# One order of work over the whole program, and query and key terms by way of DRAM, in a kernel of four cross-attention layers

### What does this kernel compute?

```python
# layer 0
q = hidden_state @ Wq + bq
k = encoder_hidden_state @ Wk + bk
v = encoder_hidden_state @ Wv + bv
...
attn = softmax(einsum('bkgld,bksd->bkgls', q, k) * scale + mask)
out = einsum('bkgls,bksd->bkgld', attn, v) ... @ Wo + bo
return layernorm(out + hidden_state) * gamma + beta
# layers 1 and 2
h = jnp.concatenate([x, latents], axis=1)
q = (latents @ q_w + q_b).reshape(b, k_len, NH, DH)
kv = (h @ kv_w + kv_b).reshape(b, p + k_len, NH, DH, 2)
...
out = rmsnorm(attn_out @ out_w + out_b + residual, postnorm_w)
out = gelu(out @ mlp_w1 + mlp_b1) @ mlp_w2 + mlp_b2
return out + residual
# layer 3
x = layer_norm(hidden_states, ln1_w, ln1_b)
... attention over the context, + residual
y = gelu(layer_norm(hidden, ln2_w, ln2_b) @ fc_w + fc_b) @ proj_w + proj_b
return residual + y
```

### Which lines change?

One list of steps is made for the whole program. A step's place is its sequence number, less how far its stage runs ahead, plus (its table time + 8) / 65; the list is sorted by it, and every engine takes its own steps from it. Table times can now be under 0 or over 57, and then a step stands among those of a neighbouring turn. All table values are new. The steps q.store and k.store are added: each of the three terms of queries and of keys is stored to DRAM when it is ready. The step "load" waits for the stack as before and for the stores, and reads whole rows of all heads from DRAM (3 transfers for the queries, 6 for the keys). The next sequence's splitting steps wait for the stores, where they waited for the loads. The head order is the natural one again, so the reordering of the weights' columns and the reordered biases go away. All transfers stay on the queue of SyncE.

```diff
+Q_RUNS = ((0, 3), (3, 2), (5, 1))
...
+TABLE = (0, 1, 1, 2)
...
-    "A ctx":          (  0.08,  -6.08,   2.33),
-    "A q.term":       ( 14.95,  14.09,  20.65),
-    "A k.l":          ( 11.60,  19.50,  11.60),
-    "A load":         ( 28.95,  22.46,  29.68),
-    "S score":        (  1.40,  -0.99,   0.92),
-    "S neg.load":     ( 44.77,  29.84,  30.57),
-    "O st":           (  2.40,   3.03,   4.71),
-    "O values":       (  6.38,   8.69,   7.76),
-    "M again":        ( -3.02,   2.84,  -2.52),
-    "M back":         (  2.34,   1.75,   5.17),
-    "M mlp1":         ( 24.82,  20.31,  20.03),
-    "M store":        ( 18.45,  33.27,  35.31),
...
+    "A q.store":       ( 19.439,  14.456,  16.824),
+    "A k.store":       (  8.780,  15.874,  19.919),
+    "A ctx":           (-25.500, -15.340,   3.499),
+    "A q.term":        ( 15.859,  14.430,  20.890),
+    "A k.l":           ( 10.863,  16.949,  15.237),
+    "A load":          ( 32.252,  19.736,  25.793),
+    "S score":         ( -0.071,  -0.793,   2.486),
+    "S neg.load":      ( 33.157,  31.284,  48.863),
+    "O st":            ( -2.514,   3.057,   5.329),
+    "O values":        (  4.333,   8.013,  13.724),
+    "M again":         (-11.901,   2.435, -32.627),
+    "M back":          (  0.740,   1.003,   4.598),
+    "M mlp1":          ( 34.531,  20.000,  23.029),
+    "M store":         ( 33.291,  77.040,  31.694),
...
+    repeat("A", "q.store", NTERM)
...
+    repeat("A", "k.store", NTERM)
...
+PERIOD, OFFSET = (65.0, 65.0, 65.0), 8.0
+
+
+def whole_order():
+
+    steps = []
+    for k in range(len(LAYERS) * B):
+        s = Seq(0, 0, k)
+        period = PERIOD[TABLE[s.cfg.n]]
+        for at, i, stage, unit, n in timetable(s.cfg):
+            steps.append((k - AHEAD[stage] + (at + OFFSET) / period, stage, i, unit, s, n))
+    for cfg in LAYERS:
+        for k in (-2, 0, 1):
+            for at, i, stage, unit, n in weight_steps(cfg, k):
+                steps.append((cfg.n * B + k + (at + OFFSET) / PERIOD[TABLE[cfg.n]], stage, i, unit, Seq(cfg.n, 0, 0), n))
+    return [(stage, unit, s, n) for _, stage, _, unit, s, n in sorted(steps, key=lambda e: e[:3])]
...
+        q_dram = [nc.dram_tensor(f"q_terms{c.n}", (B, NTERM, c.dh, c.heads, S), BF16, kind="Internal").ap()
+                  for c in LAYERS]
...
-            def turn(layer, j, k):
-                steps = []
-                for stage, ahead in AHEAD.items():
-                    s = Seq(layer, j, k + ahead)
-                    if s.cfg is not None:
-                        steps += [(step, s) for step in timetable(s.cfg) if step[2] == stage]
-                if isinstance(j, int):
-                    for cfg in LAYERS:
-                        steps += [(step, Seq(cfg.n, 0, 0)) for step in weight_steps(cfg, layer * B + k - cfg.n * B)]
-                for (_, _, stage, unit, n), s in sorted(steps, key=lambda e: e[0][:3]):
-                    if (stage, unit) in does:
-                        does[stage, unit](s, n)
-
-            for k in range(-2, NL * B + 1):
-                turn(0, 0, k)
-
+            for stage, unit, s, n in order:
+                if (stage, unit) in does:
+                    does[stage, unit](s, n)
+
+        order = whole_order()
...
-                    pe.wait_ge(mask_row_loaded[s.par], after(mask_row_loaded[s.par], s, ALL))
-                    pe.wait_ge(q_loaded[s.par], after(q_loaded[s.par], s, ALL))
-                    pe.wait_ge(k_loaded[s.par], after(k_loaded[s.par], s, ALL))
+                    pe.wait_ge(stack_loaded[s.par], after(stack_loaded[s.par], s, ALL))
...
-                    act.wait_ge(k_loaded[b.par], after(k_loaded[b.par], b, ALL))
+                act.wait_ge(k_written, after(k_written, s))
...
-                        dve.wait_ge(q_loaded[b.par], after(q_loaded[b.par], b, ALL))
+                    dve.wait_ge(q_written, after(q_written, s))
...
+            def queries_store(s, t):
+
+                cfg = s.cfg
+                dst = of(q_dram[cfg.n], s)[t].rearrange("d h s -> h d s")
+                which = (q_h, q_m, q_l)[t]
+                sp.wait_ge(which, after(which, s, ALL))
+                per = P // cfg.dh
+                for c in range(DC):
+                    sp.dma_start(dst[c * per:(c + 1) * per], q_term[:, t, c, :]).then_inc(q_written, 16)
+
+            def keys_store(s, t):
+
+                cfg = s.cfg
+                dst = of(k_dram[cfg.n], s)[t].rearrange("d h s -> h d s")
+                which = (k_h, k_m, k_l)[t]
+                sp.wait_ge(which, after(which, s, ALL))
+                per = cfg.kp // cfg.dh
+                for c in range(cfg.kc):
+                    sp.dma_start(dst[c * per:(c + 1) * per], k_term[0:cfg.kp, t, c, 0:cfg.keys]).then_inc(k_written, 16)
...
                 src = which[s.index():s.index() + 1, at:at + cfg.keys] if isinstance(s.j, int) else \
                     which[bass.ds(s.index(), 1), at:at + cfg.keys]
                 sp.dma_start(stack_k(s)[MASK_ROW:MASK_ROW + 1, :, :],
-                             src.unsqueeze(1).to_broadcast([1, cfg.kvheads, cfg.keys])).then_inc(mask_row_loaded[s.par], 16)
+                             src.unsqueeze(1).to_broadcast([1, cfg.kvheads, cfg.keys])).then_inc(loaded, 16)
+                sp.wait_ge(q_written, after(q_written, s, ALL))
                 dh = cfg.dh
-                sp.wait_ge(q_l, after(q_l, s, ALL))
-                for i, term in enumerate(Q_TERMS):
-                    sp.dma_start(stack_q(s)[dh * i:dh * (i + 1), :, :].rearrange("d (g c) q -> d g c q", c=DC),
-                                 q_term[:, term, :, :]).then_inc(q_loaded[s.par], 16)
-                sp.wait_ge(k_l, after(k_l, s, ALL))
+                terms = of(q_dram[cfg.n], s).rearrange("t d h s -> (t d) (h s)")
+                for first, n in Q_RUNS:
+                    sp.dma_start(stack_q(s)[dh * first:dh * (first + n), :, :].rearrange("p h s -> p (h s)"),
+                                 terms[0:n * dh, :]).then_inc(loaded, 16)
+                sp.wait_ge(k_written, after(k_written, s, ALL))
+                terms = of(k_dram[cfg.n], s).rearrange("t d h s -> (t d) (h s)")
                 for i, term in enumerate(K_TERMS):
-                    sp.dma_start(stack_k(s)[dh * i:dh * (i + 1), :, :].rearrange("d (g c) k -> d g c k", c=cfg.kc),
-                                 k_term[0:cfg.kp, term, 0:cfg.kc, 0:cfg.keys]).then_inc(k_loaded[s.par], 16)
+                    sp.dma_start(stack_k(s)[dh * i:dh * (i + 1), :, :].rearrange("p h s -> p (h s)"),
+                                 terms[dh * term:dh * (term + 1), :]).then_inc(loaded, 16)
```

More of the change, by code:

```diff
@@ L82, in __init__ @@
         self.norm_steps = 15 if norm == "ln" else 16
+        self.stack_dmas = len(Q_RUNS) + len(K_TERMS) + 1
         self.a_use = {name: i for i, name in enumerate(
@@ L89, in __init__ @@
                      M0: self.ot_uses + 2 + (6 if mlp else 0)}
-        self.q_per, self.k_per = P // self.dh, self.kp // self.dh
         self.width = {"q": D, "k": self.kvw, "v": self.kvw, "o": D}
@@ L94, in __init__ @@
             self.width.update(w1=FF, w2=D)
[L96 to L107, removed]
 S0, T0, O0, A0, M0 = 0, 2, 4, 5, 6
@@ L135 @@
 TIMES = {
-    "A tokens":       (  1.24,  -0.61,   3.31),
-    "A ctx":          (  0.08,  -6.08,   2.33),
[L138 to L149, removed]
-    "A q.term":       ( 14.95,  14.09,  20.65),
[L151 to L156, removed]
@@ L157 @@
-    "A k.r":          (  7.10,  17.63,   9.88),
-    "A k.m":          (  7.57,  22.10,  11.98),
-    "A k.l":          ( 11.60,  19.50,  11.60),
-    "A load":         ( 28.95,  22.46,  29.68),
-    "A ctx v":        ( 32.40,  27.58,  35.13),
-    "A ctx v.act":    ( 36.84,  39.57,  35.02),
-    "S score":        (  1.40,  -0.99,   0.92),
[L164 to L167, removed]
@@ L179 @@
-    "M divide.turn":  ( -1.05,  -5.25,  -2.36),
-    "M divide.turn+": (  0.27,   0.47,   0.60),
-    "M divide":       ( -7.25,  -4.14,  -3.15),
-    "M back":         (  2.34,   1.75,   5.17),
[L183 to L194, removed]
-    "M mlp1":         ( 24.82,  20.31,  20.03),
[L196 to L200, removed]
@@ L201 @@
-    "M mlp2+":        (  1.34,   0.62,   0.49),
-    "M mlp2.out":     ( 30.81,  34.00,  33.11),
-    "M store":        ( 18.45,  33.27,  35.31),
-    "M gamma":        ( 18.81,  18.92,  17.36),
-    "M beta":         ( 21.46,  25.55,  18.77),
+    "A tokens":        (  4.050,   3.029,   4.709),
+    "A ctx":           (-25.500, -15.340,   3.499),
+    "A ctx.hi":        (  2.078,   2.308,   4.825),
+    "A ctx.lo":        (  3.312,  -0.483,   4.411),
+    "A ctx k":         (  4.563,   4.412,   7.311),
@@ new lines @@
+    "A ctx k.act":     (  2.792,   5.977,   8.723),
+    "A norm":          (  1.205,  10.857,   5.695),
+    "A norm+":         (  0.077,   0.010,   0.379),
+    "A turn":          (  6.333,   7.046,  11.391),
+    "A turn.act":      (  7.494,   7.380,  12.189),
```

(122 more changed lines are left out.)

9 lines of the change are left out of this document (removed).

### Where does the old version spend its time?

One profiled execution on the slowest core, in us unless ns is written; L12 is line 12 of the kernel. 1 busy time (PEld: TensorE's weight loads), 2 busy tenths in 40 slices (PEclk: granted clock), 3 DMA queues, 4 the chain that ended last, 5 costly groups with the idle time before them and its releaser, 6 DMA issues. The chain is left out here.

```text
span 1544.7 us, 25959 instructions
## 1 busy us (share of the span) xinstructions
PE 1170.7 (76%) x9520; PEld 883.8 (57%) x9520; DVE 908.1 (59%) x2609; ACT 556.7 (36%) x1090; POOL 449.7 (29%) x443
## 2 busy tenths in 40 slices
PE   1356655546766999999999989999898867878775
PEld 1233433334443767777667767677676656666555
DVE  1467766667646756556655666565665565566432
ACT  5012222112213554444544445544445333333321
POOL 2001111111101622332423443223333353333332
PEclk9976666666658988989888998988988877788887
DMA  3331223343155324444225552244522232333200
GB/s 50 50 54 32 39 39 43 51 70 48 23 76 97 67 42 66 69 71 57 57 47 76 105 85 43 48 61 70 90 27 45 58 90 45 49 49 53 37 15 21
DMA packets 102278, 85.58 MB, mean 55 GB/s; under 512 B 28408, under 2 KB 96776, under 8 KB 102152
## 3 DMA queue, kind: packets, MB, share of 16 engines
q1 hardware_dynamic: 102152, 83.92, 33.8%
HBM read 31.96 MB, written 8.40 MB: 26 GB/s over the span
## 5 line engine op out<-in xcount | busy, mean ns | idle before, releaser
L1125 DVE TENSOR_REDUCE peak<-bank 128x1 f32<-128x320 f32 (+1 forms) x544 | 265.8, 498 | 158.8 <-PE bank L704 155.1
L704 PE MATMUL bank<-stacks 97*128 97x64 bf16 (+1 forms) x1280 | 213.5, 268 | 178.4 <-DMA stacks<-k_term 146.1
L704 PEld LDWEIGHTS bank<-stacks 97*128 97x128 bf16 x1280 | 89.1, 112 | 251.0 <-issue 182.5
L972 ACT ACTIVATE p_lat<-bank 128x512 f32<-128x512 f32 x256 | 148.2, 600 | 75.8 <-PE bank L737 72.5
L1347 POOL TENSOR_TENSOR h_t_lo<-h_full,h_t_hi 128x512 fp32r<-128x512 f32 x96 | 123.4, 1285 | 122.1 <-DVE h_t_hi L1224 122.1
L761 PE MATMUL bank<-p_ctx,va_ctx 128*32 128x256 f32 x1280 | 119.5, 450 | 44.0 <-DVE o_t L1162 36.7
L928 ACT ACTIVATE o_full<-bank,col 128x256 f32<-128x256 f32 x64 | 26.9, 472 | 344.2 <-PE bank L628 344.2
L597 PE MATMUL bank<-y_t_hi,w_hi 128*128 128x256 f32 x384 | 119.5, 311 | 7.2 <-POOL y_t_lo L1341 5.6
L737 PE MATMUL bank<-stacks 99*128 99x256 bf16 x512 | 110.5, 309 | 13.7 <-ACT p_lat L972 7.8
L597 PE MATMUL bank<-w_hi,h_t_hi 128*128 128x256 f32 x384 | 114.6, 298 | 2.3 <-POOL h_t_lo L1347 2.3
L1319 POOL TENSOR_TENSOR xb<-xr,row 128x256 f32<-128x256 f32 x64 | 46.7, 750 | 232.9 <-DMA xr<-in_x 232.9
(11 more groups left out here) (132 smaller groups left out, 3021.6 us busy)
## 6 DMA issues: line engine op xcount, KB each, us to landing
stacks<-q_term SPq DMA_DIRECT2D x192, 128.0 KB
stacks<-k_term SPq DMA_DIRECT2D x96, 160.0 KB
w_raw<-in_w SPq DMA_DIRECT2D x38, 256.0 KB, 3.7
x_in<-y_out SPq DMA_DIRECT2D x24, 256.0 KB, 2.9
xc<-x_in SPq DMA_DIRECT2D x24, 256.0 KB, 3.8
xr<-x_in SPq DMA_DIRECT2D x24, 256.0 KB, 3.3
c_raw<-in_ctx_t SPq DMA_DIRECT2D x32, 64.0 KB, 4.0
xc<-in_x SPq DMA_DIRECT2D x8, 256.0 KB, 7.9
```

The lines of the kernel that those rows point to most:

```text
L704: last = pe.matmul(tile(S0, n)[:, i * cfg.keys:(i + 1) * cfg.keys], stack_q(s)[0:KS, h0 + i, t * P:(t + 1) * P], stack_k(s)[0:KS, kv, :], ...
L972: act.activation(dst.rearrange("p a s -> p (a s)"), src, ACT.Exp).then_inc(exp_done, 1)
L1125: dve.tensor_reduce(peak[:, t, h0:h0 + cfg.spu], src, AX.X, ALU.max).then_inc(peak_done, 1)
```

### How fast was the old version?

| | before |
|---|---|
| time, median of 3 | 1540.33 us |
| profiled execution, its time | 1546.53 us |
| its span | 1544.7 us |
| granted TensorE clock, mean | 0.816 |
| TensorE matmul, busy | 1170.7 us (76%) |
| TensorE weight load, busy | 883.8 us (57%) |
| VectorE, busy | 908.1 us (59%) |
| ScalarE, busy | 556.7 us (36%) |
| GpSimd, busy | 449.7 us (29%) |
| DMA | 85.58 MB, mean 55 GB/s |

### What was expected?

It took the chain of hand-overs to set layer 0's time and TensorE to bound the latent layers. Sum: 40 + 12 + 8 = 60 us less, minus some 5 us for stores: 1540 - 55 = 1485 us, range 1415 to 1560.

### What happened to the run time?

The edit saved 7.5% of the run time.

The changed kernel takes 1428.06 us, median of 4 runs (1419.61 to 1441.92), against 1540.07 us before, 112 us less. The ratio is 0.9254, 95% interval 0.9177 to 0.933; it leaves out the slowest run (1441.92 us), which counts as a slow one because it lies over 1.5% above the fastest. That run is also the profiled one (span 1440.1 us, mean granted clock 0.842, where the other three had 0.839, 0.861 and 0.840).

The account below looks back on a forecast made before the run.

Parts of the forecast that it names:

- the mechanism in layer 0: Layer 0's stack loads: rows of 16 KB replace 512-byte pieces, so an estimated 7 us instead of 12 per sequence.
- the reading of the layers behind it: Latent layers: TensorE 91% busy at a granted clock of 0.90, so it bounds them; the change touches mostly layer 0.
- 12 us for all three: The three layers other than layer 0: a quarter of some 50 us of stack wait saved, 12 us.
- 48 us forecast: Layer 0: 40 us from faster stack loads plus 8 us from the context load's earlier place.
- a faster burst: Layer 0's stack loads: 7 us instead of 12 in each of 8 sequences, 8 x 5 = 40 us less.
- a context load that rises: Layer 0's context load: some 26 table units earlier, its wait off the chain only in part, 8 x 1 us less.
- the term that was mis-sized: Layers behind layer 0: 12 us less, a quarter of the 50 us of stack wait counted there.
- 50 of the 146.1 us: Waits for the stack: about 96 us in layer 0's 8 sequences, so some 50 us left for the other three layers.
- The stores, counted at 5 us: DMA queue: 20.9 MB of added stores fit beside the compute; some 5 us lost to stores ahead of loads.
- The other side's case: Per sequence, 2 us for loads behind stores, 1 us for TensorE's order: 1540 + 32 x 3 - 60 = 1576 us; slower 0.25.

### Why was the prediction wrong?

The forecast was 1485 us, 55 us less; 112 us less were measured. The direction was right, and so was the mechanism in layer 0. The step that failed is the reading of the layers behind it. The prediction took 91% busy at a clock of 0.90 as "TensorE bounds them", and so counted 12 us for all three, a quarter of the waits that it placed there. Layers 1 and 2 alone gave 38 us, the border to them 10 us and layer 3 another 8 to 9 us.

**The main cause.** Between the release of a stack (two sequences back) and the next scores lies a burst of transfers, and TensorE waits for it. The change makes that burst shorter, because the loads read rows of up to 16 KB in 9 transfers where 12 copies moved pieces of at most 640 bytes. Two runs show it from both sides. The kernel before with half of the copies left out, transfers and bytes alike, and nothing else of the change, took 1419.58 us (ratio 0.922). The changed kernel with the rows in DRAM broken into pieces of at most 640 bytes, in the same transfers and bytes, took 1509.19 us, so 81 of the 112 us hang on the long rows. With the way through DRAM alone, in the old order, the kernel took 1481.01 us (59 us); with the new order alone, copies direct, 1499.49 us (41 us). 59 + 41 = 100 us, near the 112 us of both together.

The profiled executions, stretch by stretch (us; a wait for the stack is one of TensorE for its terms or its peaks):

| | before | order alone | DRAM alone | both | both, short pieces | before, half of the copies |
|---|---|---|---|---|---|---|
| up to the first output of layer 0 | 139.6 | 142.6 | 130.6 | 140.7 | 146.5 | 117.2 |
| first to last output of layer 0 | 339.8 | 315.3 | 311.6 | 291.2 | 311.1 | 287.9 |
| from there to layer 1's first | 64.4 | 54.3 | 67.3 | 54.0 | 54.7 | 59.7 |
| layers 1 and 2 | 693.9 | 695.3 | 654.1 | 655.7 | 689.2 | 644.0 |
| layer 3 | 303.7 | 287.3 | 303.4 | 295.1 | 302.4 | 299.8 |
| waits for the stack, whole program | 146.1 | 147.3 | 97.1 | 103.6 | 149.3 | 41.5 |
| of it between layer 0's outputs | 73.1 | 49.1 | 45.3 | 31.4 | 44.0 | 22.8 |
| of it in layers 1 and 2 | 25.3 | 39.2 | 8.9 | 15.5 | 36.0 | none |
| clock in layers 1 and 2 | 0.89 | 0.90 | 0.94 | 0.93 | 0.90 | 0.95 |
| falls of the clock there (rows of 4 us) | 16 | 15 | 10 | 11 | 15 | 8 |

Each column is one execution. Executions of one kernel differ by some us in a stretch: with only the output's store moved, layers 1 and 2 took 688.9 us in place of 693.9.

**Layer 0: 48 us forecast, 48.6 us measured, and the agreement is luck.** The prediction took 12 us of wait per sequence down to 7 us by a faster burst (8 x 5 = 40 us) and gave the order 8 us, for a context load that rises. With the way through DRAM alone the layer's first to last output took 28 us less, with the order alone 25 us less, three times what was given to it. In this layer time follows the wait for the stack almost us for us: 28 us less of it with DRAM alone, 24 us less with the order alone, 50 us less with half of the copies, where the layer takes 52 us less. The burst was right in kind: from the first issue to the waiting score it fell from 17.6 to 11.8 us.

**Layers 1 and 2: the term that was mis-sized.** Their 38 us come by the way through DRAM (40 us with that alone, nothing with the order alone). The waits that the prediction counted there were even fewer than it thought: it placed 50 of the 146.1 us behind layer 0, and the trace has 8.7 us at the border, 25.3 us in layers 1 and 2 (some 2 us in each sequence) and none in layer 3. The waits got 10 us shorter, and the stretch 38 us. 13 of these are idle time and 25 us are the same matmuls at a clock of 0.93 for 0.89. In the sequences looked at the granted clock fell to 0.50 behind the wait, for 7 to 10 us. The busy time was itself partly a cost of the wait. Over the six kernels of the table a lower clock and more falls go with longer waits for the stack. That is a correlation, from one execution each: the clock was not changed by itself, and it still fell 8 times in the trace with half of the copies, where TensorE did not wait for the stack there at all. The Trainium skill, "TensorE: Matmul & The Clock Gate", section "HAM oscillation — how this bites in real kernels", describes a kernel whose waits for transfers drop the clock again at every tile. Here the traces agree in kind: TensorE was busy 5.25, 5.08 and 5.41 us of the 8 us in which three falls in a row began, and 7.5 of 8 us where the clock held.

**The border to layer 1 and layer 3, not in the sum.** The first output of layer 1 came 64 us after layer 0's last, and 54 us with the change; the order alone gives the same 54 us, the way through DRAM alone 67 us. Layer 3 gave 8 to 9 us. The order alone gives 16 us there and the way through DRAM nothing, so it is the order's too, as far as single executions can tell.

**The stores, counted at 5 us.** They add 21.4 MB to the queue (83.92 to 105.35 MB), and its packets took no longer for it: 33.8% of a span of 1544.7 us became 35.5% of 1440.1 us. In SyncE's queue only one wait for a store was found, of 1.1 us. The other side's case, 3 us more in each of 32 sequences, did not come about.

**What was expected of the experiments and failed.** That the loads of layer 0 were held by the output's store ahead of them in SyncE's queue, as the trace's largest SyncE wait said (158.6 us between 150 and 400 us), was wrong: with the store moved behind them the kernel took 1536.35 us (ratio 0.9983), since the stack comes free at almost the same time. Neither the order nor the way through DRAM carries the gain by itself, as the two theories had it. And steps that cross a turn are a small part: held inside their turns the kernel took 1440.19 us.

**Left open.** How the long rows' gain is divided between fewer and cheaper issues and faster movement; both count. In layer 0, 7.9 us of issuing became 3.2 us, which is 4.7 of the 5.8 us that the burst got shorter. In a latent sequence each of the changed kernel and of the one with short pieces, the last issue ended 6.1 and 5.9 us after the first began, but the waiting score came 14.4 and 15.8 us after that first one. Why the new order shortens layer 0's wait for the stack is not known either. With it VectorE waits less for the context's load (96.0 us in the whole program before, 21.6 with the order alone), but no run changed that by itself, and with all steps held inside their turns layer 0 still took only 298.0 us.

### What carries over to other kernels?

Where a buffer's refill cannot start before its last reader is done, everything between that moment and the next matmul is exposed: move bytes in long rows there, even at the price of storing them once more beforehand, off that path. Look for a stretch of low clock behind a wait of TensorE and count it as a possible cost of the wait, and do not call a layer bound by TensorE before its busy time has been looked at beside the granted clock in steps of a few us. A wait that the trace names last may have another right behind it; moving one table value tells. And a wait can move instead of going: add up the waits of every instruction that reads the buffer.

### What did the runs show of the hardware?

The issue of a transfer took time on SyncE here, and it depended on the shape: in layer 0 12 copies from SBUF took 7.9 us (0.65 us each), 9 loads of long rows 3.2 us (0.35 us each), the same 9 loads in short pieces 6.3 us (0.70 us each).

Pieces of 512 and 640 bytes were a burden: the same 105.35 MB took 101,224 packets and 35.5% of 1440.1 us on 16 engines (8,180 us of packet time), and 184,936 packets and 41.0% of 1507.2 us (9,887 us) in short pieces, by these numbers 20 ns for each packet more. The Trainium skill, "DMA: Bandwidth & Descriptors", section "Specifications", gives 512 bytes as the least transfer for line rate. The runs differ: most pieces of the broken rows had 512 or 640 bytes (128 for the keys from the context alone), and breaking the rows cost 81 us. Its section "Why small descriptors are slow (HBM only)" says that transfers between SBUF and SBUF don't suffer from small ones. No run here copies from SBUF to SBUF in long rows, so that is not tested; with the same order, direct copies in such pieces (147.3 us of waits for the stack) were as slow for TensorE as loads from DRAM in short pieces (149.3 us).
